# Splitting the first expert's gate weights on GpSimd during the threshold search, with fillers recounted and passed steps counted by an accumulator

**Trace summary.** The page is one execution under the profiler, slowest core; times in us unless marked ns, Lnnn a source line. Parts: engine busy times, 40 slices in busy tenths (PEclk is TensorE's granted clock), DMA queues, the critical chain, the costliest instruction groups (busy, mean ns, idle before and its releaser), DMA issues.

```text
span 1927.6 us, 33422 instructions
## 1 busy us (share of the span) xinstructions
PE 1783.2 (93%) x11132; PEld 1422.5 (74%) x11132; DVE 1231.2 (64%) x4053; ACT 964.0 (50%) x2658; POOL 544.5 (28%) x763
## 2 busy tenths in 40 slices
PE   4788999999998999899999999981999999999997
PEld 2455677786866767577777777761889998999896
DVE  6677677776867666667676777657664445444452
ACT  1355657575666756656656665630133334233431
POOL 2241433424242311111111111110425334534431
PEclk8687999999999999999999999995899999999998
DMA  6111010101101010002101110012213221222210
GB/s 208 39 36 64 1 62 1 61 9 53 38 8 58 2 34 16 20 21 73 34 2 34 34 34 26 2 42 68 86 45 121 94 73 42 82 79 66 63 40 21
DMA packets 74242, 90.99 MB, mean 47 GB/s; under 512 B 16523, under 2 KB 64310, under 8 KB 74072
## 3 DMA queue, kind: packets, MB, share of 16 engines
q1 hardware_dynamic: 61464, 67.88, 10.8%
q0 software_dynamic: 9472, 16.77, 3.1%
q10 hardware_dynamic: 3136, 4.21, 0.6%
HBM read 71.00 MB, written 25.00 MB: 50 GB/s over the span
## 4 chain that ended last, share of the span: by engine, by line
PE 74%; issue 10%; DVE 6%; POOL 2%; ACT 2%; DMA 2%; POOLq 1%; DVEq 1%; SPq 1%; ACTq 0%
PE bank L1576 17%; PE bank L1017 17%; PE bank L1591 9%; PE bank L965 6%; PE bank L1000 6%; PE bank L949 6%; PE bank L921 2%; PE bank L1176 2%; PE bank L1039 2%; PE bank L976 1%; PE bank L901 1%; DVE probs L2253 1%; PE bank L922 1%; DVE at_least L2860 1%; POOLq L3070 1%
## 5 line engine op out<-in xcount | busy, mean ns | idle before, releaser
L1699 ACT ACTIVATE probs<-probs,nmax 128x128 f32<-128x128 f32 (+2 forms) x768 | 381.0, 501 | 62.6 <-DVE nmax L2253 62.4
L965 PE MATMUL bank<-cst,probs 128*128 128x128 f32 x1536 | 235.1, 280 | 17.0 <-ACT probsT L1707 9.1
L965 PEld LDWEIGHTS bank<-cst,probs 128*128 128x128 f32 x1536 | 182.6, 143 | 65.2 <-issue 25.7
L1576 PE MATMUL bank<-xeT,gate_w 128*128 128x480 f32 x768 | 189.1, 382 | 1.6 <-issue 1.6
L1576 PE MATMUL bank<-xeT,up_w 128*128 128x480 f32 x768 | 187.8, 380 | 0.0
L2395 DVE COPY probsT<-bank 128x384 f32<-128x384 f32 x256 | 141.1, 551 | 68.3 <-PE bank L965 67.1
L1591 PE MATMUL bank<-down_w,hT 128*120 128x256 f32 x1536 | 181.3, 280 | 0.0
L1591 PEld LDWEIGHTS bank<-down_w,hT 128*120 128x120 f32 x1536 | 179.9, 181 | 0.1
L3010 DVE TENSOR_TENSOR prod<-bank,sil 128x480 f32<-128x480 f32 x128 | 84.0, 656 | 147.8 <-PE bank L1576 132.0
L3113 POOL COPY rinv<-rowsum 128x384 f32<-128x384 f32 x80 | 40.9, 511 | 485.1 <-DVE o1T L2275 292.9
L1707 ACT COPY probsT<-bank 128x384 f32<-128x384 f32 x256 | 121.7, 476 | 111.3 <-PE bank L965 102.4
(11 more groups left out here) (321 smaller groups left out, 3357.2 us busy)
## 6 DMA issues: line engine op xcount, KB each, us to landing
gate_raw<-in_L_ffn_gate_w SPq DMA_DIRECT2D x8, 1024.0 KB
up_raw<-in_L_ffn_up_w SPq DMA_DIRECT2D x8, 1024.0 KB
down_raw<-in_L_ffn_down_w SPq DMA_DIRECT2D x8, 1024.0 KB, 5.7
img<-in_x SPq DMA_DIRECT2D x8, 768.0 KB
residual_rows<-x SPq DMA_DIRECT2D x8, 384.0 KB, 2.5
residual_rows<-h_in SPq DMA_DIRECT2D x8, 384.0 KB, 3.6
xr<-residual_rows SPq DMA_DIRECT2D x8, 384.0 KB, 4.3
hr<-residual_rows SPq DMA_DIRECT2D x8, 384.0 KB, 3.6
```

What stands on the lines that cost most here:

```text
L965: last = tr(ps[bank][:, P * q:P * (q + 1)], probs[:, n % 4, SEG[t] + P * j:SEG[t] + P * (j + 1)], ident)
L1576: last = mm(ps[bank][:, 0:HALF], w[:, wp, c, P * m:P * (m + 1)], xeT[:, xp, c, HALF * hf:HALF * (hf + 1)], start=(c == 0 and k == 0), stop ...
L1699: last = f(p, p, ACT.Exp, bias=nmax[:, n % 4, t:t + 1], scale=-1.0, accum_out=rowsum[:, where, t:t + 1])
```

**Timings so far.**

| what | before |
|---|---|
| time, median of 3 runs | 1924.7 us (1924.65 to 1927.76) |
| the profiled execution | 1929.46 us, span 1927.6 us |
| TensorE busy in the span | 1783.2 us (93%) |
| VectorE, ScalarE, GpSimd busy | 1231.2, 964.0, 544.5 us |
| granted TensorE clock, 1290 to 1296 us / 1296 to 1302 us | 0.93 / 0.50 |
| granted clock 1320 to 1340 us (search) | 0.50 |
| granted clock 1372 to 1380 / 1380 to 1388 / 1388 to 1404 us | 1.00 / 0.57 to 0.58 / 1.00 |
| search, first count to last choice | 1307.60 to 1346.19 us |
| one reduction of the search (L2871); one reading of the accumulator (L2860) | 152 ns; 79 ns |
| one count of a search step (L2860, 96x256) | 472 ns |
| fillers after the first index (L908) | 1362.84 to 1377.29 us, 110 records |
| first gather issue of GpSimd; undisturbed ones of that stretch | at 1364.23 us, 1.17 us; 1.07 us each |
| loads of the second expert's gate and up weights issued | at 1371.38 and 1371.79 us |
| DMA busy share 1368 to 1372 / 1372 to 1376 / 1376 to 1380 us | 0.13 / 0.89 / 1.05 |
| six up products at 1388.18 us | 1.46 us |

**Reference program.**

```python
def _L1_ffn_ref(hidden_states, router_gate, gate_w, up_w, down_w):
    ...
    x = hidden_states.reshape(-1, H)
    T = x.shape[0]
    cap = int(CAPACITY_FACTOR * ((T * K + E - 1) // E))
    probs = jax.nn.softmax(x @ router_gate, axis=-1)
    topw, topi = jax.lax.top_k(probs, K)
    topw = topw / (topw.sum(-1, keepdims=True) + 1e-09)
    gates = jnp.zeros((T, E), x.dtype).at[jnp.arange(T)[:, None], topi].set(topw)
    top_g, tok_idx = jax.lax.top_k(gates.T, cap)
    xe = x[tok_idx]
    h = jax.nn.silu(jnp.einsum('ech,ehi->eci', xe, gate_w)) * jnp.einsum('ech,ehi->eci', xe, up_w)
    ye = jnp.einsum('eci,eih->ech', h, down_w) * top_g[..., None]
    out = jnp.zeros_like(x).at[tok_idx.reshape(-1)].add(ye.reshape(-1, H))
    return out.reshape(B, S, H)
...
h = h + _L1_ffn_ref(_layernorm(h, axis=-1), L1_ffn_router_gate, L1_ffn_gate_w, L1_ffn_up_w, L1_ffn_down_w)
```

**Patch.**

- GpSimd makes the lower parts of the first expert's gate and up weights, as soon as ScalarE has made the upper parts; VectorE's call for this expert is gone. The semaphore that lets the next weights load is given there.
- In the first 11 search steps the choice is a count of the passed candidates by an accumulating instruction, from which the next candidates and the threshold are made by multiply and add; the last 4 steps keep the comparison, reduction and bitwise or.
- The small product of each step takes fp32r operands, with 4 columns in place of 3.
- Fillers: 12 and 3 new ones at the last norm, 24 in place of 55 ahead of the gathered rows, 5 new ones between their transposes and the first gate product.

```diff
+EXACT = (GATE_BITS - 8) // 2
...
+            ("cnt", [GROUPS, STEPS + 1], F32R),
+            ("thr_rows", [GROUPS, P], F32), ("same_r", [GROUPS, GROUPS], F32R), ("want", [P, E], F32),
...
             by_group_half(0)
+            stay_warm(12)
             transposed(EPI, 0, "lnE", x_moe, lambda t: pe.wait_ge(norm_ready[LN_MOE], NT * (B - 1) + t + 1))
+            stay_warm(3)
             router_products(EPI, 0)
...
-                mm(ps[7][0:GROUPS, 0:STEPS], const_cols("same_expert")[0:GROUPS, :], cnt[:], start=True, stop=True) \
+                mm(ps[7][0:GROUPS, 0:STEPS + 1], same_r[:], cnt[:], start=True, stop=True) \
                     .then_inc(counts_taken, 1)
...
             last.then_inc(filled[bank], 1)
-            stay_warm(55)
+            stay_warm(24)
...
             rows_transposed(ROUTE, 0, 0, (0,))
+            stay_warm(5)
             gates(EXPERT0, 0, 0, {2: lambda: rows_transposed(ROUTE, 0, 0, (1,)), SLOTS_AT: other_slots})
...
             v.memset(thr[:], 0)
+            v.memset(cnt[:].bitcast(F32), 0.0)
+            v.tensor_copy(same_r[:], const_cols("same_expert")[0:GROUPS, :])
...
                 last.then_inc(counts_ready, 1)
-                if r > 0:
+                step = 1 << (GATE_BITS - 2 * r - 2)
+                if r > EXACT:
                     tt(thr[:], thr[:], best[:], ALU.bitwise_or)
+                elif r > 0:
+                    stt(thr[:], wins[:], float(4 * step), thr[:], ALU.mult, ALU.add)
                 if r + 1 < SEARCH:
                     then()
                     tt(ahead[:], thr[:].to_broadcast([GROUPS, STEPS]), bits[:, r + 1, :], ALU.bitwise_or)
                 dve.wait_ge(counts_taken, r + 1)
+                if r < EXACT:
+                    ts(won_f[:], ps[7][0:GROUPS, 0:STEPS], float(CAP), 0.0, ALU.is_ge, ALU.add, accum_out=wins[:])
+                    then()
+                    stt(cand[:], wins[:].to_broadcast([GROUPS, STEPS]), float(step), ahead[:], ALU.mult, ALU.add)
+                    then()
+                    continue
                 stt(won[:], ps[7][0:GROUPS, 0:STEPS], float(CAP), bits[:, r, :], ALU.is_ge, ALU.mult)
                 then()
                 v.tensor_reduce(best[:], won[:], AX.X, ALU.max)
...
             v.tensor_copy(col_f[:], col_i[:])
             then()
-            gate_lowers(0)
...
             pool.wait_ge(rows_cleared, 1)
+            pool.wait_ge(gate_upper, 1)
+            for w, raw in ((gate_w, gate_raw), (up_w, up_raw)):
+                last = g.tensor_tensor(w[:, 1].rearrange("p c n -> p (c n)"), raw[:],
+                                       w[:, 0].rearrange("p c n -> p (c n)").bitcast(F32), ALU.subtract)
+            last.then_inc(gate_split, 1)
             pool.wait_ge(gates_stored, 16)
```

More of the change, by code:

```diff
@@ L489, in early_fusion_kernel @@
         end_r = end_e + 4 * 8 * E * TILES
-        (sel_eq, scan, earlier, hot_code, kinds, by_group, at_least, cand, ahead, won, thr, best, cnt, thr_rows,
-         want, gts_tok, code, col_i, row_i, low_i, first_i, first_f, first_row, first_col), first_part_end = region(
+        (sel_eq, scan, earlier, hot_code, kinds, by_group, at_least, cand, ahead, won, thr, best, wins, won_f, cnt, thr_rows,
+         same_r, want, gts_tok, code, col_i, row_i, low_i, first_i, first_f, first_row, first_col), first_part_end = region(
             end_r, ("sel_eq", [P, 2, E * TILES], F32), ("scan", [P, 2, E * TILES], F32), ("earlier", [P, 2, E * TILES], F32),
@@ L495, in early_fusion_kernel @@
             ("cand", [GROUPS, STEPS], I32), ("ahead", [GROUPS, STEPS], I32), ("won", [GROUPS, STEPS], I32),
-            ("thr", [GROUPS, 1], I32), ("best", [GROUPS, 1], I32), ("cnt", [GROUPS, STEPS], F32),
-            ("thr_rows", [GROUPS, P], F32), ("want", [P, E], F32),
+            ("thr", [GROUPS, 1], I32), ("best", [GROUPS, 1], I32), ("wins", [GROUPS, 1], F32), ("won_f", [GROUPS, STEPS], F32),
+            ("cnt", [GROUPS, STEPS + 1], F32R),
+            ("thr_rows", [GROUPS, P], F32), ("same_r", [GROUPS, GROUPS], F32R), ("want", [P, E], F32),
             ("gts_tok", [P, TILES, E], F32), *[(n, [P, 2 * TILES], I32) for n in ("code", "col_i", "row_i", "low_i")],
```

**Outcome.** About level: a run takes 0.25% less time than it did.

The changed kernel is faster, by less than half of what was forecast. Over 20 runs each its median is 1923.11 us (1918.95 to 1929.87) and that of the kernel before 1929.04 us (1924.65 to 1934.41); the ratio is 0.9975, with a 95% interval of 0.9967 to 0.9984, which at 1929 us is 4.8 us (3.1 to 6.4). The profiled execution has a span of 1919.8 us, 7.8 us less than that of before; it is one execution each, and runs of one kernel differ by 10 us.

The account below looks back on a forecast made before the run. TensorE bounds nearly everywhere, but from about 1290 to 1381 us a chain of VectorE, GpSimd, a transfer and short products sets the end. 1.3 + 3 + 1.6 - 0.2 + 6.5 + 2 is 14.2 us: 1910.5 us, range 1905.5 to 1916.

Parts of the forecast that it names:

- during the search: First gather: with the split made then, the fourth issue should end near 1369.7 us, not 1372.3.
- the way to a slower kernel: Search: GpSimd's subtractions hold it 9 us or more, clock falls, rows no earlier; about 1929 us; chance of slower 0.02.
- The search without the hold: Search: fp32r pass saves 3 us, accumulator for reduction 1.6 us; two more small operations cost 0.2 us.
- The last norm: Router products at the last norm: if the fillers hold the clock, about 1.3 us go.
- The gather: First expert's gather: earlier fourth issue, rows landing some 2.5 us later without the next load; about 6.5 us earlier.
- The five fillers behind the transposes: First four groups of six products: clock held by five fillers saves another 2.8 us, of which 2 counted.

**Why the prediction was wrong.**

The forecast was 1910.5 us, 14.2 us under the 1924.7 us that three runs of the kernel before had given. Measured was 1923.11 us beside 1929.04 us for the kernel before over 20 runs, 5.9 us less by medians and 4.8 by the ratio. So 4.3 us of the 12.6 us between forecast and time are the scatter of the three runs, and 8.3 us are the change's. The main cause is one missing term: GpSimd's two subtractions for the first expert's weights (the split, which had been VectorE's) held VectorE for 8.3 us in the threshold search, on the path that sets the end. With zeros filled in place of the subtractions the search took 35.5 us, with the subtractions 43.8, and the kernel was 8.4 us faster (1915.64 us for 1924.02).

- **The step that failed:** the split was counted as free once it was made "during the search". The search's stretch was forecast 4.4 us shorter and came out 3.7 us longer (43.81 us for 40.14). It holds two VectorE operations of 4.45 and 4.38 us, each about as long as the GpSimd subtraction that it ran beside; they take 0.15 and 0.16 us in other steps. The forecast did name such a hold, from an operation that took 1.46 us beside a GpSimd fill, and priced it at 9 us; but it stood as the way to a slower kernel, needed two other failures as well, and had no term in the sum. With 9 us more the sum is 1919.5 us, above the range's end at 1916.
- **What that row shows:** the 1.46 us were taken by the addition of a constant beside a fill, which is not what the change put into the search. Just ahead of it, beside the same fill, an operation on two tensors ran at its usual 0.18 us (timeline of the kernel before):

```profile
1303.05 1.80 POOL L3249 MEMSET old<- 128x2048 f32 x1
1303.32 0.18 DVE L2352 TENSOR_TENSOR r_a<-r_b,kv 128x24 f32<-128x24 f32 x1
```

The search's operations beside fills, in the run with zeros, took their usual 0.15 and 0.16 us. What is held beside a subtraction is of another kind: `thr`, `ahead` and `cand`, each with two inputs in SBUF, beside a GpSimd instruction that reads SBUF. The counts (one tensor from SBUF) and the choice (from PSUM) were not lengthened. The Trainium skill has this rule in "SBUF — State Buffer", section "Who interferes with whom": a VectorE instruction with two SBUF inputs contends with a GpSimd instruction that reads SBUF, not with one that only writes it, and the one that comes second waits for the whole of the other. The traces agree: 4.45 us beside a subtraction of 4.49, 0.15 beside a fill, and 0.26 to 0.43 beside pieces of some 0.4 us. No run gives one and the same operation one input and then two, so that the second input is what matters is not shown by itself.

- **The search without the hold:** 4.4 us less forecast (one fp32r pass for two, an accumulator for the reduction, two more small operations ahead), 4.65 us less measured with zeros filled (40.14 to 35.49). That the total fits is in part luck. The small product took 0.32 us for 0.48, 0.16 us less and not 0.2, which is 2.4 us in 15 steps and not 3. A step with the new choice lasted 2.18 us for 2.57, so that the choice gave the other 0.23 us, 2.5 us in 11 steps and not 1.6.
- **The last norm:** 1.3 us forecast from a clock held by fillers, 1.47 us measured; the router products took 1.48 us at a granted clock of 0.97 and not 2.70 at 0.50. No run leaves these fillers out, so that they held the clock is argued.
- **The gather:** 6.5 us forecast, 6.69 measured. The two parts missed in opposite ways: from the first issue to the end of the fourth it took 6.10 us, not the 5.5 forecast, and the rows landed 1.88 us later, not 2.5. The cause given, the split's place, holds: with the split back on VectorE and the new number of fillers kept, the gather took 13.4 us again, not 8.0. Of that difference 2.0 us lie in the slower first four issues (8.07 us for 6.10 from the first start to the fourth end) and 3.5 in the landing of the rows (5.35 us for 1.88) beside the next weights' load. The load moved with the split in every run, so the share of each is read from the traces and not shown apart. The other 1.25 us to the 14.67 us of before also lie in the landing; their cause stays open.
- **The five fillers behind the transposes:** 2 us forecast, 1.75 measured. In the changed kernel's profile the clock was 0.66 around them, so the transposes and the fillers themselves were slow (1.54 and 2.35 us), and then the products ran at full speed after a first group of 1.75 us. In a second trace of the same kernel, in that with zeros filled and in that with the subtraction in pieces, transposes and fillers ran at the higher level (1.04 and 1.29 us) and this stretch took 7.91 us for 10.58 before, 2.67 us less. No run leaves the five fillers out, so their part in this is argued too.
- Unforecast, the slots' stretch took 0.9 us less, mostly in 24 products that took 3.29 us for 4.15 at a higher granted clock (0.88 for 0.51 over 1360 to 1364 us). In the five traces of the changed kernel and its variants these products took 3.05 to 3.81 us and the stretch 16.41 to 17.17, so its size is left to chance.

The terms of the forecast sum to -14.2 us; with the hold of 8.3 us they make -5.9. That this is the difference of the medians to a tenth is luck: the stretches of the two profiles add up to -7.1 us, and the ratio gives -4.8.

**What to carry to other kernels.**

Moving work to an idle engine is free only if the busy one does not need what it uses: look at which operands of the small operations on the critical path come from SBUF, and what the other engine reads at that time. Where a long GpSimd instruction must run beside a chain of short VectorE operations with two SBUF inputs, cut it into pieces: here 16 pieces per tensor took GpSimd longer and brought the hold from 8.3 to 1.65 us. A row of the old profile that shows an operation far longer than its sisters is worth a term in the sum, not only a sentence on the rival.

**What the runs showed of the hardware.**

A VectorE operation on one element per partition waited 4.3 us for a GpSimd subtraction of 128x2048 values, and the next one for the second subtraction, which had already started (1315.60 us) when VectorE came to it (1315.73 us). GpSimd was slowed beside VectorE, too: while VectorE subtracted the same tensors in 2.29 us each, two gather issues of GpSimd took 3.00 and 1.90 us, in the kernel before and again with the split put back, where the same two took 1.09 to 1.40 and 1.53 us with the split elsewhere. And a GpSimd fill, which held none of the two-input operations, goes with a hold of an operation with one input: adding a constant to 128x3 values took 1.46 us beside a fill of 1.80, before the change and after it, and the same addition on 128x21 values, with GpSimd idle, 0.17 us.
